# Moving network one's small layers from the last adjacency aggregate of network four into the first pass over the next graph

### Which function is being tuned?

```python
m = adj @ x;  x = ln(x + tanh(concat(x, m) @ W1 + b1) @ W2 + b2)      # network one
x = ln(x + adj @ (x @ Wg) + bg)                                        # network two
h = x @ We
for i in range(3): h = relu(adj @ (h @ Wl[i] + bl[i]))
x = ln(x + (h @ Wp + bp) * mask)                                       # network three
h = x
for i in range(3): h = relu(adj @ (h @ V[i] + c[i]))
x = ln(x + (h @ Vout + bout) * mask)                                   # network four
```

### What was edited?

On TensorE the last aggregate of slot 1 (`aggregate(7, 1, u)`) is issued whole. Network one's first layer of the next slot 0 comes right behind it, then 5 of the 16 steps of the next slot 1's first pass (two matmul instructions each), network one's second layer, the output layer of the old slot 1, and the other 11 steps. On ScalarE and VectorE the order is changed to go with that: the tanh and the squares of the next slot 0 come after both halves of slot 1's last aggregate, the norms of the two overlap, and the splitting of the adjacency slots 1 and 2 now stands together behind the rounding of the next slot 0's normalized x, right before `take_messages(1, u + 1)`.

```diff
@@ -595,18 +595,17 @@
                     split_adj(0, u + 1, u, range(3, SLOTS))
                     take_messages(0, u + 1)
 
+                    take_aggregate(7, 1, u, range(0, 1))
+                    split_adj(1, u + 1, u, range(0, 1))
+                    take_aggregate(7, 1, u, range(1, 2))
                     act.wait_ge(ln_scaled[0], n_node(7, 1, u))
                     tanh(0, u + 1)
                     for h in range(2):
                         square(0, 0, u + 1, h)
-                    take_aggregate(7, 1, u, range(0, 1))
+                    norm(7, 1, u)
                     for h in range(2):
                         round_xn(0, 0, u + 1, h)
-                    split_adj(1, u + 1, u, range(0, 1))
-                    take_aggregate(7, 1, u, range(1, 2))
-                    split_adj(1, u + 1, u, range(1, 2))
-                    norm(7, 1, u)
-                    split_adj(1, u + 1, u, range(2, 3))
+                    split_adj(1, u + 1, u, range(1, 3))
                     take_messages(1, u + 1)
 
                     act.wait_ge(agg_done[1], n_agg(7, 1, u))
@@ -815,9 +814,12 @@
                     center_x(0, u + 1)
                     split_adj(0, u + 1, range(3, SLOTS))
                     scale(7, 0, u)
-                    norm(0, 0, u + 1)
                     split_adj(1, u + 1, range(0, 1))
+                    shift(0, 0, u + 1)
                     shift(7, 1, u)
+                    scale(0, 0, u + 1)
+                    for h in range(2):
+                        split_stat(0, u + 1, 1, features_of(xn[0], 1, h), h)
                     center_x(1, u + 1)
                     scale(7, 1, u)
                 else:
@@ -1050,8 +1052,12 @@
                     stage(k, s, u, k0, s0, u)
                 if more:
                     stage(0, 0, u + 1, 7, 0, u)
-                    stage(7, 1, u, 0, 0, u + 1)
-                    stage(0, 1, u + 1, 7, 1, u)
+                    aggregate(7, 1, u, 0, None)
+                    first_dense(0, 0, u + 1)
+                    aggregate(0, 1, u + 1, 0, 5)
+                    second_dense(0, 0, u + 1)
+                    first_dense(7, 1, u)
+                    aggregate(0, 1, u + 1, 5, None)
                 else:
                     last_aggregate(u, 0, 0, 6)
                     first_dense(7, 0, u)
```

### What does the profiler show before the change?

How to read it: one execution, slowest core, us unless ns; L and a number is a source line. 1 busy time by engine, 2 the same in 40 slices (tenths; PEclk the granted TensorE clock), 3 DMA queues, 4 the chain that set the end, 5 groups by cost and what they waited for, 6 DMA issues and landing times.

```text
span 716.0 us, 9971 instructions
## 1 busy us (share of the span) xinstructions
PE 702.6 (98%) x4230; PEld 533.6 (75%) x4230; DVE 304.9 (43%) x532; ACT 274.7 (38%) x451; POOL 115.4 (16%) x113
## 2 busy tenths in 40 slices
PE   6899999999999999999999999999999999999997
PEld 2368888887656888888665788888855588888886
DVE  4764214324657313331666622242275552134214
ACT  5554213524455412431545432253255442125212
POOL 0262001000336000200036400100023520010000
PEclk9999999999999999999999999999999999999999
DMA  9625000000704200000340700000034000000000
GB/s 342 253 71 210 1 0 1 1 1 5 260 17 183 97 1 1 1 1 0 108 158 16 279 2 1 1 0 1 1 128 141 13 1 0 1 1 1 1 0 31
DMA packets 10396, 41.70 MB, mean 58 GB/s; under 512 B 2416, under 2 KB 2928, under 8 KB 6256
## 3 DMA queue, kind: packets, MB, share of 16 engines
q1 hardware_dynamic: 10352, 41.06, 15.9%
HBM read 38.96 MB, written 2.10 MB: 57 GB/s over the span
## 4 chain that ended last, share of the span: by engine, by line
PE 95%; DMA 3%; DVE 1%; ACT 1%; SPq 0%; issue 0%; DVEq 0%
PE agg L989 69%; PE agg L948 6%; PE agg L866 4%; PE den L866 4%; PE agg L961 4%; DMA raw<-adj_t 3%; PE den L853 3%; PE den L840 2%; PE agg L1006 1%; PE den L879 1%; PE agg L891 1%; PE den L891 0%; DVE a_lo L635 0%; ACT a_hi L456 0%; SPq L300 0%; PE den L1018 0%
## 5 line engine op out<-in xcount | busy, mean ns | idle before, releaser
L989 PE MATMUL agg<-a_hi,stat 128*128 128x512 f32 x1056 | 334.8, 393 | 0.0
L989 PEld LDWEIGHTS agg<-a_hi,stat 128*128 128x128 f32 x1056 | 195.8, 188 | 47.3 <-issue 8.1
L989 PE MATMUL agg<-a_lo,stat 128*128 128x512 f32 x560 | 219.1, 391 | 0.0
L989 PEld LDWEIGHTS agg<-a_lo,stat 128*128 128x128 f32 x560 | 105.1, 188 | 25.0 <-issue 3.2
L491 ACT ACTIVATE work<-agg 128x512 f32<-128x512 f32 x70 | 41.8, 597 | 177.7 <-PE agg L989 177.7
L989 PE MATMUL agg<-a_hi,xstat 128*128 128x512 f32 x256 | 101.1, 395 | 0.0
L989 PE MATMUL agg<-a_lo,xstat 128*128 128x512 f32 x256 | 100.5, 392 | 0.0
L635 DVE TENSOR_TENSOR a_lo<-raw,a_hi 128x2048 fp32r<-128x2048 f32 x32 | 73.0, 2289 | 26.9 <-ACT a_hi L456 26.7
L658 DVE TENSOR_TENSOR work<-den,bias 128x512 f32<-128x512 f32 x32 | 22.2, 692 | 142.1 <-PE den L866 142.1
L415 POOL TENSOR_TENSOR xn<-xn,spare 128x512 f32<-128x512 f32 x16 | 36.0, 2250 | 276.4 <-DVE xstat L641 276.4
L563 ACT ACTIVATE stat<-work 128x512 fp32r<-128x512 f32 x64 | 40.5, 633 | 87.9 <-DVE work L658 87.9
(11 more groups left out here) (86 smaller groups left out, 608.4 us busy)
## 6 DMA issues: line engine op xcount, KB each, us to landing
raw<-adj_t SPq DMA_DIRECT2D x32, 1024.0 KB, 6.7
x_in<-x SPq DMA_DIRECT2D x8, 256.0 KB, 5.6
node_in<-x_feat SPq DMA_DIRECT2D x16, 128.0 KB, 6.4
out<-spare SPq DMA_DIRECT2D x7, 256.0 KB, 2.0
w_whole<-whole SPq DMA_DIRECT2D x1, 352.0 KB, 9.3
bias<-biases SPq DMA_DIRECT2D x1, 352.0 KB, 9.6
work<-weights SPq DMA_DIRECT2D x1, 320.0 KB, 11.9
mk<-mask SPq DMA_DIRECT2D x8, 4.0 KB, 7.2
```

Source lines behind the costliest of these rows:

```text
L989: ins = nc.tensor.matmul(agg[s][:, cols(h)], stationary[:, c, at], src[s][:, c, cols(h)], start=(c == 0 and i == 0), stop=(c == CH - 1 and ...
```

### How fast was the old version?

| what | before |
|---|---|
| median of 3 runs | 717.94 us (717.38 to 719.17) |
| profiled execution, its time | 717.75 us |
| profiled execution, its span | 716.0 us |
| TensorE matmuls (PE) busy | 702.6 us, 98% of the span |
| VectorE (DVE) busy | 304.9 us, 43% |
| ScalarE (ACT) busy | 274.7 us, 38% |
| GpSimd (POOL) busy | 115.4 us, 16% |
| chain that ended last | PE 95%, DMA 3%, DVE 1%, ACT 1% |

### Faster or slower?

Slower: a run takes 1.2% more time than it did.

| what | before | after |
|---|---|---|
| median of 5 runs | 717.38 us (716.82 to 719.17) | 727.12 us (725.76 to 727.63) |
| ratio to before, 95% interval | | 1.0125 (1.0113 to 1.0138) |
| profiled execution, its time | 717.75 us | 725.76 us |
| profiled execution, its span | 716.0 us | 724.0 us |
| PE, DVE, ACT, POOL busy in us | 702.6, 304.9, 274.7, 115.4 | 706.0, 303.4, 274.4, 116.8 |

A forecast was written before the change was run, and what follows sets the result against it. The prediction took TensorE to bound the kernel at all three turns. A 3.3 us wait less 0.3 us saved, 3 x (3.3 - 0.3) = 9 us, gave 726.9 us, with 722.0 to 729.5 us expected.

The forecast's parts named there:

- the rounding of the next slot 0 comes 5.0 to 5.6 us after the second layer: On ScalarE, the rounding follows network one's second layer by 5.0 to 5.6 us, against 5.0 us before.
- splits and copies end 10.0 to 10.6 us after that layer: On ScalarE, two adjacency slots of 1.9 us each and 1.2 us of node_in copies end 10.0 to 10.6 us after it.
- TensorE wants node_in 6.8 to 7.0 us after that layer: On TensorE, output layer (0.93), 22 first-pass matmuls (4.7) and five of the next aggregate (1.2) take 6.8 to 7.0 us.
- the wait is 3.3 us a turn: TensorE would stand about 3.3 us at network one's first layer of slot 1 in each turn.
- 0.3 us a turn is saved by fewer changes of tile: On TensorE, the aggregate loses two breaks and two returns to the full tile, saving an estimated 0.3 us per turn.
- Its two terms: Per turn, 3.3 us lost to TensorE waiting for node_in, less 0.3 us saved by the unbroken aggregate.

### Why was the prediction right?

The prediction was 726.9 us and the kernel took 727.12 us. The main cause is the one that it named: at each of the three turns from one pair of graphs to the next, TensorE stands idle in front of network one's first layer of slot 1, because ScalarE, which works in program order, does two splits of the adjacency matrix before it copies that layer's input to node_in. (A turn is measured from the start of slot 1's last aggregate to the end of the next stage 1 of slot 0; it took 30.77 us before.) TensorE waited 1.86 us there at the first turn, and the layer then took 1.60 instead of 1.06 us, as its halves were released one copy at a time. With the two splits alone moved to places where ScalarE was idle, and all else of the change kept, the kernel took 719.18 us instead of 727.12 and the turn 31.13 us instead of 33.55: this wait is 2.42 us of the 2.78 us that each turn lost.

The Trainium skill, "TensorE: Matmul & The Clock Gate", in its opening table of figures, calls ScalarE's queue strict first in, first out. The trace agrees: the copies began at 207.21, 2.5 us after their sums were there at about 204.7, right behind the two splits of together 3.70 us.

Point by point:

- **That the rounding of the next slot 0 comes 5.0 to 5.6 us after the second layer: right.** The layer ended at 198.47 and the second rounding at 203.70, 5.23 us later. That is 0.2 us more than before, with VectorE's shift of the old slot 1 in between.
- **That splits and copies end 10.0 to 10.6 us after that layer: nearly right.** They ended at 208.40, 9.93 us after it.
- **That TensorE wants node_in 6.8 to 7.0 us after that layer: too early.** It wanted it after 1.08 + 5.17 + 1.36 = 7.61 us, since the output layer took 1.08 us and not 0.93, and the rest of the first pass ran 0.235 us for a matmul and not 0.21; the odd break, of which more below, is in that.
- **That the wait is 3.3 us a turn: mis-sized; it measured 2.42.** The later demand and the slightly earlier copies leave 9.93 - 7.61 = 2.32 us. That the layer could begin on the first of the two copies, at 207.93, gained next to nothing: it ended at 209.53, 1.13 us after the second copy, and the layer alone takes 1.06 us.
- **That 0.3 us a turn is saved by fewer changes of tile: wrong in its sign as a net term.** With the wait taken away, the turn was still 31.13 - 30.77 = 0.36 us longer than before. The prediction took the layers to cost the same in the first pass, as they did (1.01 and 0.62 us), and overlooked that a break after 5 of 16 steps is odd: each step serves one of TensorE's two column halves, so at the end of each part of the pass one half runs without the other beside it. With the break after 4 steps instead, and the splits moved as well, the kernel took 717.59 us and the turn 30.31 us, so the odd break costs 0.82 us a turn. Put into the kernel before, as its only change, the odd break made it 0.33% slower (0.20 to 0.45%).
- **What the change itself saves is 0.46 us a turn.** That is 30.77 - 30.31, with an even break and no wait: the unbroken aggregate gains 0.46 us (11.10 against 11.56 us), while the faster pass (6.87 against 7.02 us) and the slower output layer (1.08 against 0.93 us) cancel out. Three turns make about 1.4 us of the whole kernel; the measured ratio gives 0.1 to 1.9 us.

So per turn the measured loss is 2.42 (wait) + 0.82 (odd break) - 0.46 (fewer breaks in the aggregate) = 2.78 us. The forecast was 3.3 - 0.3 = 3.0 us. Its two terms were off by 0.9 and 0.7 us in opposite directions, which is why the sum came out so close; the closeness of 0.2 us is partly luck.

When the even break was put into the changed kernel without moving the splits, the time fell to 724.96 us, although TensorE still waited for node_in as long as with the odd break (6.4 us against 6.3 in all). An earlier second layer moved the whole chain up to the copies with it, by 0.84 us. That gain ahead of the wait came through because it also moved what was waited for.

### What carries over to other kernels?

When work is moved on the engine that sets the time, follow the other engines' program order up to the next thing that the first engine will want. Here TensorE lost time to an engine that is busy for 38% of the span: 3.70 us of work that fitted into 4.5 us of that engine's idle time stood in front of a 0.6 us copy that was wanted at once. Put work that no one waits for into the gaps, and the awaited work ahead of it. And where two halves of TensorE's columns run side by side, break the loop only where both halves have done the same number of steps.

### What did the runs show of the hardware?

- **A column half alone is not faster.** In the first pass, two 128x64 matmuls on the two column halves go in 0.43 us, and one on its own takes 0.43 us as well. The Trainium skill, "TensorEngine Tiling (Array Packing)", section "Key Properties", says that different tiles can load weights and multiply in parallel; the rows agree, and add that an unpaired step leaves the other half empty for 2 x 0.43 us.
- **A change of tile costs far less than the idle weight load suggests.** The weight load sat idle for 0.81 us when the first pass gave way to the 64x64 layer or to the full tile, but two matmuls of the pass ran meanwhile: from the pass's last load (203.69) to the full tile's first (204.64) is 0.95 us, against 0.86 us for two slots of 0.43 us, so 0.09 us more. When the 64x64 layer gave way to the 128x64 output layer, the profile names no idle time, and yet that layer took 1.08 us instead of the 0.93 us that it takes behind the first pass, which has the same tile. The same section says that a change of the tiling mode drains TensorE; the rows agree in that the next load did not start under the last matmuls of the old tile, as loads do inside the pass. Two breaks of the aggregate cost 0.46 us here beyond the inserted layers' own 1.01 and 0.62 us.
- **A wait of 1.86 us did not slow what came after it.** The granted clock was 1.00 of full speed from 195 to 213 us, with the wait in it, which is the upper of its two levels (2.4 GHz), and the seven matmuls behind the wait took 1.81 us, against 1.82 us before.
